# The head of a graph-attention and mixture-of-experts layer: x summed by two engines, smaller first transfers, other idle matmuls

## The chip, the cores and the metric

The kernel runs on one core of a Trainium2 chip. The core has five engines that run side by side and wait for one another through semaphores: TensorE (PE, matmuls), VectorE (DVE), ScalarE (ACT), GpSimd (POOL) and SyncE (SP, which here only issues DMAs). The metric is the device time of one execution in microseconds (us), lower is better. Of the kernel before, three runs are shown.

## The reference, cut to what matters

```python
x = x + gnn(layernorm(x))         # x is 96 x 1024, float32
x = x + ffn(layernorm(x))
# gnn: q = xn @ wq.T + bq;  k, v likewise;  q2 = q @ wiq.T + biq;  k2, v2 likewise  (all weights 1024 x 1024)
#      mask: softplus(edge_type_weights)[edge_type - 1] set at [src, dst], in order, -inf elsewhere, w[3] on an empty diagonal
#      scores = q2 k2^T / 8 + mask (16 heads of 64), softmax, times v2, then @ wo.T + bo
# ffn: router, top 2 of 8 experts, gelu(xn @ W1[e] + b1) @ W2[e] + b2, weighted sum
def layernorm(x, eps=1e-5):
    return (x - mean(x)) / sqrt(var(x) + eps)
```

Nine float32 weight matrices of 4 MB each are read once, and everything is kept in float32 precision. The change touches the first layernorm, the first four of 36 weight chunks and the preparation of the edge list.

## The kernel before, in words

Each matrix is cut into four chunks of 1 MB, in the order of the list `ORDER`. SP issues x and then the chunks one after another into a ring of eight buffers; from the ninth on it waits until the buffer is free. Every engine runs a program written out by hand, in the order of its lines, so a late wait holds up all that stands behind it on that engine.

There are two kinds of chunk. A stationary chunk (numbers 0, 1, 6, 8, ...) is used as float32: 16 matmuls, 32 passes of 96 columns in the trace, straight from the ring (L814). A split chunk (2, 3, 4, 5, 7, ...) is split for precision into a high part w_hi and a rest w_lo: ACT casts the ring buffer to w_hi in two halves (L380 and L381 for chunks 2 and 3, L385 and L386 for chunks 4 and 5), DVE subtracts w_hi from the ring to give w_lo in the same halves (L642, L636), and PE then runs three matmuls for each tile of x (L853 to L855, L837 to L840).

The first layernorm works on x transposed, `x_sb`, with the 1024 features on 128 partitions and 8 tiles, and 96 rows of x in each tile. DVE sums the eight tiles (L535), PE multiplies the sum with a matrix of 1/1024 that gives every partition the mean (L871), DVE subtracts it in two halves (L539), ACT squares (L363), DVE sums the squares (L543). Chunk 0 is multiplied with the centred x before the variance is known. Behind it PE sums the variance (L882), DVE adds epsilon (L559), POOL raises it to the power -1/2 (L340), DVE makes a diagonal of it (L561) and subtracts the high part of the centred x (`g_lo`, L672), which all split chunks need. PE turns the diagonal into a row for each partition (L886).

Beside that the edge list is prepared. A cast to bf16 of its rows (`erow_b`, L547, DVE) feeds three matmuls (L890), whose results ACT copies out (L393). Five small DVE steps (L550 to L556) give codes for POOL's twelve `dst_hot` steps (L344). POOL also fills constants at the start. ACT issues five small loads (L356 to L360): bias columns, edge columns, edge rows, and two rows broadcast to 96 partitions, `tw` with 16 bytes and `br_sb` with 32 bytes for each partition.

Before and between its first matmuls PE runs idle ones on a zeroed tile `warm`, 512 columns each: `WARM` = 8 before the mean (L867), `WARM_2` = 4 behind it (L873). The tile is zeroed by POOL (L318).

Of the kernel before, what the change touches and what calls it, by code (L numbers as in the profile page):

```python
# [5 lines left out]
ALU = mybir.AluOpType  # L6
# [7 lines left out]
P = 128  # L14
N = 96
# [42 lines left out]
WARM = 8  # L58
WARM_2 = 4
# [5 lines left out]
def gnn_ffn_kernel(nc, xT, x, weights, cols, edge_cols, edge_rows, type_weights, bo, b1, br, b2, out):  # L65
    ctx = ExitStack()
    with ctx:
# [6 lines left out]
        def sem(name):  # L74
            return ctx.enter_context(nc.semaphore(name))
# [90 lines left out]
        x_landed = sem("x_landed")  # L166
        xn_landed = sem("xn_landed")
# [6 lines left out]
        warm_ready = sem("warm_ready")  # L174
        chunk_done = sem("chunk_done")
# [124 lines left out]
        @block.sync  # L300
        def _(sp):
            sp.dma_start(x_sb[:, :, :], xT).then_inc(x_landed, 16)
            for c in range(CHUNKS):
                if c >= RING:
                    old = c - RING
                    if old in SPLIT:
                        sp.wait_ge(lo_done, SPLIT.index(old) + 1)
                    else:
                        sp.wait_ge(chunk_done, old + 1)
                sp.dma_start(ring[:, c % RING], weights[c]).then_inc(w_landed[c % RING], 16)  # L310
            for i, (lo, hi) in enumerate(OUT_PARTS):
                sp.wait_ge(res_ready, i + 1)
                sp.dma_start(out[:, lo:hi], res[:, lo:hi]).then_inc(stored, 16)
            sp.wait_ge(stored, 16 * len(OUT_PARTS))

        @block.gpsimd
        def _(pool):
            pool.memset(warm[:, :], 0.0).then_inc(warm_ready, 1)  # L318
            pool.memset(mean_w[:, :], 1.0 / D).then_inc(const_done, 1)
# [17 lines left out]
            pool.wait_ge(const_done, 8)  # L337
# [17 lines left out]
        def _(act):  # L355
            act.dma_start(cols_sb[:, :, :], cols).then_inc(cols_landed, 16)  # L356
            act.dma_start(ecol[:, :, :], edge_cols).then_inc(edges_landed, 16)
            act.dma_start(erow[:, :], edge_rows).then_inc(rows_landed, 16)
            act.dma_start(tw[:, 0, :], type_weights.to_broadcast([N, TYPES])).then_inc(small_landed, 16)
            act.dma_start(br_sb[:, :], br.to_broadcast([N, EXPERTS])).then_inc(small_landed, 16)  # L360

            act.wait_ge(centered, 2)
# [152 lines left out]
        def _(dve):  # L515
# [30 lines left out]
            dve.wait_ge(rows_landed, 16)  # L546
            dve.tensor_copy(erow_b, erow).then_inc(rows_ready, 1)  # L547

            dve.wait_ge(edges_landed, 16)
            then(dve.tensor_copy(ecol_f[:, :, :], ecol[:, :, :]))  # L550

            then(dve.tensor_scalar(code[:, :], ecol_f[:, 2, :], 0.0, float(TYPES), ALU.is_equal, ALU.mult))
            then(dve.tensor_tensor(code[:, :], code[:, :], ecol_f[:, 2, :], ALU.add))
            dve.wait_ge(const_done, 8)
            dve.tensor_tensor(code[:, :], code[:, :], weight_of_col[:, :], ALU.mult).then_inc(codes_ready, 1)
            then(dve.scalar_tensor_tensor(key_col[:, :], ecol_f[:, 0, :], float(N), ecol_f[:, 1, :],  # L556
                                          ALU.mult, ALU.add))
# [4 lines left out]
            dve.wait_ge(cols_landed, 16)  # L562
# [240 lines left out]
        def _(pe):  # L803
            def stationary_chunk(c, rhs, ready):

                landed(pe, c)
# [3 lines left out]
                for t in range(PER):  # L810
                    for kt in range(KT):
# [75 lines left out]

            pe.wait_ge(rows_ready, 1)
            for i in range(3):
                nc.tensor.matmul(aux[i][:, :], key_w[:, :], erow_b[:, 512 * i:512 * (i + 1)],  # L890
                                 start=True, stop=True).then_inc(keys_done, 1)
# [9 lines left out]
            out_split_chunk(2, g_hi, g_lo)  # L901
            out_split_chunk(3, g_hi, g_lo)
# [180 lines left out]
```

## Time and profile before

| | us |
|---|---|
| runs | 137.81, 137.68, 136.70 (median 137.68) |
| profiled execution, its own time | 137.53 |
| its span, first to last instruction | 135.7 |
| PE busy | 130.6 (96% of the span) |
| DVE, ACT, POOL busy | 102.1, 79.9, 28.3 |
| moved by DMA | 39.97 MB, 295 GB/s over the span |

The profile shows one execution. A row of the timeline gives the start and the length of an instruction or of several alike (x4 is four), both in us, and in brackets how long the engine had been idle before and for whom. A matmul's length contains its drain, so rows of PE overlap; the distance between starts is its pace. The waits name the engine whose work ended an idle time. The profiled execution's own time is 1.83 us longer than its span.

### The profile page before, as it was taken

Reading aid. Unit: us, or ns where it says so; the run is one execution under the profiler, and the core shown is the slowest. Engines: PE = TensorE matmul, PEld = TensorE weight load, DVE = VectorE, ACT = ScalarE, POOL = GpSimd, SP = SyncE. Lnnn points to the kernel's source line nnn. Section 1 sums busy time; section 2 is a strip of 40 time slices with the busy share of each in tenths; the row PEclk is TensorE's granted clock in tenths of the full one; section 3 lists DMA queues with packets and bytes.
Section 4 is the critical chain, followed back from the end, with each engine's and each line's share of the span. In section 5 each row is a group of like instructions: output and inputs, shape, how many; then the busy total and the mean of one; then the engine's idle time right before and its main releaser. Section 6 shows DMA issues by size and latency. Waiting matters only on the chain.

```text
span 135.7 us, 2195 instructions
## 1 busy us (share of the span) xinstructions
PE 130.6 (96%) x866; PEld 104.5 (77%) x866; DVE 102.1 (75%) x160; ACT 79.9 (59%) x122; POOL 28.3 (21%) x43
## 2 busy tenths in 40 slices
PE   5799999999999999999999999999999999999992
PEld 2389899788887989988988876676766787658881
DVE  0574999779842795856699958898896988988561
ACT  0340989298506106048964287989891998974600
POOL 7101999997000000000006000000000070000000
PEclk9999999999999999999999999999999999999999
DMA  4999999999999999989999999999976000000012
GB/s 128 405 276 421 427 420 427 420 420 425 413 420 423 423 425 425 386 314 398 349 255 391 420 411 425 418 340 362 372 251 266 0 5 0 0 0 0 0 40 81
DMA packets 6541, 39.97 MB, mean 295 GB/s; under 512 B 1210, under 2 KB 1402, under 8 KB 1924
## 3 DMA queue, kind: packets, MB, share of 16 engines
q1 hardware_dynamic: 5664, 38.54, 71.3%
q10 hardware_dynamic: 868, 1.31, 3.8%
q8 instruction: 7, 0.11, 0.3%
q14 instruction: 2, 0.02, 0.0%
HBM read 39.45 MB, written 0.39 MB: 294 GB/s over the span
## 4 chain that ended last, share of the span: by engine, by line
PE 91%; DMA 2%; DVE 2%; issue 2%; ACT 1%
PE acc L814 27%; PE acc L837 9%; PE acc L840 8%; PE acc L839 8%; PE stat L837 6%; PE stat L840 6%; PE stat L839 6%; DMA q<-xT 2%; PE aux L897 2%; PE aux L853 2%; PE aux L855 1%; PE aux L854 1%; PE aux L837 1%; PE aux L840 1%; PE aux L839 1%
## 5 line engine op out<-in xcount | busy, mean ns | idle before, releaser
L630 DVE TENSOR_TENSOR w_lo<-ring,w_hi 128x2048 fp32r<-128x2048 f32 x16 | 38.4, 2406 | 3.0 <-ACT w_hi L371 3.0
L371 ACT CAST w_hi<-ring 128x2048 fp32r<-128x2048 f32 x16 | 29.9, 1902 | 0.0
L636 DVE TENSOR_TENSOR w_lo<-ring,w_hi 128x1024 fp32r<-128x1024 f32 x16 | 18.9, 1228 | 1.7 <-ACT w_hi L385 1.6
L344 POOL TENSOR_SCALAR hid_all<-x_all,ecol_f,code 128x96 bf16<-128x96 f32 x12 | 19.7, 1649 | 0.0
L837 PE MATMUL acc<-w_hi,a_hi 128*96 128x512 f32 x40 | 16.2, 404 | 0.0
L840 PE MATMUL acc<-w_hi,a_lo 128*96 128x512 f32 x40 | 15.8, 394 | 0.0
L839 PE MATMUL acc<-w_lo,a_hi 128*96 128x512 f32 x40 | 15.7, 393 | 0.0
L814 PEld LDWEIGHTS acc<-q,ring 128*128 128x128 f32 x128 | 14.8, 192 | 0.2
L814 PEld LDWEIGHTS acc<-k,ring 128*128 128x128 f32 x128 | 14.8, 192 | 0.2
L814 PE MATMUL acc<-k,ring 128*128 128x96 f32 x128 | 14.9, 275 | 0.0
L814 PE MATMUL acc<-q,ring 128*128 128x96 f32 x128 | 14.9, 274 | 0.0
L837 PE MATMUL stat<-w_hi,g_hi 128*96 128x512 f32 (+1 forms) x32 | 11.9, 373 | 0.0
L840 PE MATMUL stat<-w_hi,g_lo 128*96 128x512 f32 (+1 forms) x32 | 11.7, 365 | 0.0
L839 PE MATMUL stat<-w_lo,g_hi 128*96 128x512 f32 (+1 forms) x32 | 11.7, 364 | 0.0
L385 ACT CAST w_hi<-ring 128x1024 fp32r<-128x1024 f32 x8 | 8.4, 1047 | 4.0 <-DMA ring<-weights 4.0
L349 POOL TENSOR_TENSOR x_all<-x_all,hid_all 96x1024 f32<-96x1024 f32 x1 | 2.5, 2453 | 37.8 <-DMA hid_all<-bo 37.8
L352 POOL TENSOR_TENSOR rstd_n<-rscr_n,mhalf 96x1 f32<-96x1 f32 x1 | 2.6, 2552 | 35.9 <-DVE rscr_n L760 35.9
L814 PEld LDWEIGHTS acc<-xc,ring 128*128 128x128 f32 x64 | 8.4, 212 | 0.4 <-issue 0.3
L840 PEld LDWEIGHTS acc<-w_hi,a_lo 128*96 128x96 f32 x40 | 6.5, 161 | 2.8
L837 PEld LDWEIGHTS acc<-w_hi,a_hi 128*96 128x96 f32 x40 | 6.5, 161 | 2.6
L386 ACT CAST w_hi<-ring 128x1024 fp32r<-128x1024 f32 x8 | 8.4, 1044 | 0.0
L376 ACT ACTIVATE v2n<-stat,rstd_n 96x512 f32<-96x512 f32 x3 | 2.1, 684 | 10.7 <-PE stat L840 10.6
(176 smaller groups left out, 233.3 us busy)
## 6 DMA issues: line engine op xcount, KB each, us to landing
ring<-weights SPq DMA_DIRECT2D x36, 1024.0 KB, 10.1
q<-xT SPq DMA_DIRECT2D x1, 384.0 KB, 3.3
x_all<-x ACTq DMA_DIRECT2D x1, 384.0 KB, 5.6
hid_all<-bo ACTq DMA_DIRECT2D x1, 384.0 KB, 7.3
b_all<-b ACTq DMA_DIRECT2D x1, 384.0 KB, 8.5
out<-v2n SPq DMA_DIRECT2D x1, 192.0 KB, 2.1
out<-v2n SPq DMA_DIRECT2D x2, 96.0 KB, 1.7
cols_sb<-cols ACTq DMA_DIRECT2D x1, 56.0 KB, 3.4
```

The lines of the kernel that those rows point to most:

```text
L344: last = pool.tensor_scalar(dst_hot[:, c], iota_f[:, :], ecol_f[:, 1, c:c + 1], code[:, c:c + 1], ALU.is_equal, ALU.mult)
L371: act.copy(w_hi[:, parts_of(c)], ring[:, c % RING]).then_inc(hi_done, 1)
L385: act.copy(w_hi[:, parts_of(c), 0:PER], ring[:, c % RING, 0:PER]).then_inc(early_hi, 1)
L386: act.copy(w_hi[:, parts_of(c), PER:], ring[:, c % RING, PER:]).then_inc(hi_done, 1)
L630: dve.tensor_tensor(w_lo[:, parts_of(c)], ring[:, c % RING], w_hi[:, parts_of(c)].bitcast(F32), ALU.subtract).then_inc(lo_done, 1)
L636: dve.tensor_tensor(w_lo[:, parts_of(c), part], ring[:, c % RING, part], w_hi[:, parts_of(c), part].bitcast(F32), ALU.subtract).then_inc(m ...
L814: last = nc.tensor.matmul(acc_of(c)[:, N * t:N * (t + 1)], w[:, t, kt], rhs[:, kt], start=(kt == 0), stop=(kt == KT - 1))
L837: nc.tensor.matmul(out_, hi[:, kt], w_hi[:, parts_of(c), i, first:end], start=(m != W2 and kg == 0 and i == 0), stop=False)
L839: nc.tensor.matmul(out_, hi[:, kt], w_lo[:, parts_of(c), i, first:end], start=False, stop=False)
L840: last = nc.tensor.matmul(out_, lo[:, kt], w_hi[:, parts_of(c), i, first:end], start=False, stop=(kg == 1 and i == KG - 1))
L853: nc.tensor.matmul(to, hi[:, kt], w_h[:, :, kt], start=(kt == 0), stop=False)
L897: last = nc.tensor.transpose(to[:, N * t:N * (t + 1)], rows[:, P * kt:P * (kt + 1)], ident[0:N, 0:N])
```

## The change

VectorE sums only the first five tiles of x. The last three go through PE as three matmuls with the same matrix of 1/1024, and the matmul of the sum is added to them in the same accumulator. x is loaded in two transfers, five tiles on SP's queue and three on ACT's. The mean is subtracted in four steps of two tiles in place of two of four. Chunk 0 is loaded in two halves, and PE waits for each half by itself. The five small loads leave the head of ACT's queue: three stand behind chunk 2 on SP's queue, two behind chunk 4. VectorE zeroes the warm tile. There are six idle matmuls before the mean and one behind it, where there were eight and four. The cast of the edge rows goes to POOL, and PE's three matmuls on them go behind chunk 2. DVE's five small edge steps go behind its subtractions for chunk 3.

```diff
-WARM = 8
-WARM_2 = 4
+WARM = 6
+SUM_TILES = 5
...
-            sp.dma_start(x_sb[:, :, :], xT).then_inc(x_landed, 16)
-            for c in range(CHUNKS):
+            sp.dma_start(x_sb[:, 0:SUM_TILES, :], xT[:, 0:SUM_TILES, :]).then_inc(x_landed, 16)
+            sp.dma_start(ring[:, 0, 0:PER], weights[0][:, 0:PER]).then_inc(first_landed, 16)
+            sp.dma_start(ring[:, 0, PER:KG], weights[0][:, PER:KG]).then_inc(w_landed[0], 16)
+            for c in range(1, CHUNKS):
...
+                if c == 2:
+                    sp.dma_start(cols_sb[:, :, :], cols).then_inc(cols_landed, 16)
+                    sp.dma_start(erow[:, :], edge_rows).then_inc(rows_landed, 16)
+                    sp.dma_start(ecol[:, :, :], edge_cols).then_inc(edges_landed, 16)
+                if c == 4:
+                    sp.dma_start(tw[:, 0, :], type_weights.to_broadcast([N, TYPES])).then_inc(small_landed, 16)
+                    sp.dma_start(br_sb[:, :], br.to_broadcast([N, EXPERTS])).then_inc(small_landed, 16)
...
-            pool.memset(warm[:, :], 0.0).then_inc(warm_ready, 1)
...
             pool.tensor_tensor(rstd_n[:, 0:1], rscr_n[:, 0:1], mhalf[:, :], ALU.pow).then_inc(rstd_n_ready, 1)
+
+            pool.wait_ge(rows_landed, 16)
+            pool.tensor_copy(erow_b, erow).then_inc(rows_ready, 1)
 
             pool.wait_ge(codes_ready, 1)
...
+            act.dma_start(x_sb[:, SUM_TILES:KT, :], xT[:, SUM_TILES:KT, :]).then_inc(x_rest_landed, 16)
...
+            dve.memset(warm[:, :], 0.0).then_inc(warm_ready, 1)
             dve.wait_ge(x_landed, 16)
-            dve.tensor_reduce(part[:, 0], x_sb[:, :, :].rearrange("p t n -> p n t"), axis=AX_X, op=ALU.add)\
+            dve.tensor_reduce(part[:, 0], x_sb[:, 0:SUM_TILES, :].rearrange("p t n -> p n t"), axis=AX_X, op=ALU.add)\
                 .then_inc(part_ready, 1)
             dve.wait_ge(mean_done, 1)
-            for i in range(2):
-                dve.tensor_tensor(quad(xc, i), quad(x_sb, i), stat[:, 0:N].unsqueeze(1).to_broadcast([P, KG, N]),
+            for i in range(4):
+                dve.tensor_tensor(pair_of(xc, i), pair_of(x_sb, i), stat[:, 0:N].unsqueeze(1).to_broadcast([P, PER, N]),
                                   ALU.subtract).then_inc(centered, 1)
...
             out_split_lo(2)
             out_split_lo(3)
+            edge_codes()
             dve.wait_ge(rstd_done, 1)
...
-            pe.wait_ge(const_done, 8)
+            pe.wait_ge(mean_w_ready, 1)
+            pe.wait_ge(x_rest_landed, 16)
+            for kt in range(SUM_TILES, KT):
+                nc.tensor.matmul(stat[:, 0:N], mean_w[:, :], x_sb[:, kt], start=(kt == SUM_TILES), stop=False)
             pe.wait_ge(part_ready, 1)
-            nc.tensor.matmul(stat[:, 0:N], mean_w[:, :], part[:, 0], start=True, stop=True).then_inc(mean_done, 1)
-            for i in range(WARM_2):
-                nc.tensor.matmul(acc[ACC - 1][:, :], warm[:, 0:P], warm[:, :], start=True, stop=True)
+            nc.tensor.matmul(stat[:, 0:N], mean_w[:, :], part[:, 0], start=False, stop=True).then_inc(mean_done, 1)
+            nc.tensor.matmul(acc[ACC - 1][:, :], warm[:, 0:P], warm[:, :], start=True, stop=True)
...
+            pe.wait_ge(first_landed, 16)
+            stationary_chunk(0, xc, ready_centered, second=w_landed[0])
...
+            pe.wait_ge(xc_lo, 1)
+            out_split_chunk(2, g_hi, g_lo)
             pe.wait_ge(rows_ready, 1)
```

`edge_codes` holds the five DVE steps of L550 to L556, unchanged. In the order of the instructions three places matter. The first is DVE's program from the sum of the squares to the copy of rstd. Before:

```order
L543 TENSOR_REDUCE part<-k 128x96
L547 CAST v2n<-probT 2x1536
L550 CAST ecol_f<-ecol 128x36
L552 TENSOR_SCALAR code<-ecol_f 128x12
L553 TENSOR_TENSOR code<-code,ecol_f 128x12
L555 TENSOR_TENSOR code<-code,weight_of_col 128x12
L556 SCALAR_TENSOR_TENSOR key_col<-ecol_f 128x12
L559 TENSOR_SCALAR rscr_n<-stat 96x1
L561 TENSOR_SCALAR rdiag<-ident,rstd_n 96x96
L672 TENSOR_TENSOR g_lo<-xc,g_hi 128x768
L642 TENSOR_TENSOR w_lo<-ring,w_hi 128x2x512 x4
L676 COPY rstd<-stat 128x96
```

With the change (v2n<-probT is the cast of the edge rows, code and key_col are the edge codes):

```order
L554 TENSOR_REDUCE part<-k 128x96
L570 TENSOR_SCALAR rscr_n<-stat 96x1
L572 TENSOR_SCALAR rdiag<-ident,rstd_n 96x96
L682 TENSOR_TENSOR g_lo<-xc,g_hi 128x768
L652 TENSOR_TENSOR w_lo<-ring,w_hi 128x2x512 x4
L560 CAST ecol_f<-ecol 128x36
L562 TENSOR_SCALAR code<-ecol_f 128x12
L563 TENSOR_TENSOR code<-code,ecol_f 128x12
L564 TENSOR_TENSOR code<-code,weight_of_col 128x12
L565 SCALAR_TENSOR_TENSOR key_col<-ecol_f 128x12
L687 COPY rstd<-stat 128x96
```

The cast has left this engine, and the five edge steps have moved from ahead of the variance to behind the four subtractions for chunks 2 and 3. The second place is POOL's program, where the cast arrives between the power and the twelve dst_hot steps:

```order
L347 CAST x_all<-x_all 128x96
L351 TENSOR_TENSOR rstd_n<-rscr_n,mhalf 96x1
L354 CAST v2n<-probT 2x1536
L358 TENSOR_SCALAR hid_all<-x_all,ecol_f,code 128x96 x12
```

Before, the dst_hot steps stood directly behind the power. The third place is SP's queue at its start (q<-xT is x, ring<-weights the chunks):

```order
L305 DMA q<-xT 128x480
L306 DMA ring<-weights 128x1024
L307 DMA ring<-weights 128x1024
L315 DMA ring<-weights 128x2048 x2
L317 DMA cols_sb<-cols 128x112
L318 DMA probT<-edge_rows 2x1536
L319 DMA ecol<-edge_cols 128x36
L315 DMA ring<-weights 128x2048 x2
L321 DMA tw<-type_weights 96x4
L322 DMA br_sb<-br 96x8
L315 DMA ring<-weights 128x2048 x31
```

Before, it held x as one load and 36 whole chunks, and the five small loads were the first on ACT's queue.

## Rows read from the trace of the kernel before

**Rows 1.** The page's chain of work that ended last, by engine.
```profile
PE 91%; DMA 2%; DVE 2%; issue 2%; ACT 1%
```
**Rows 2.** All waits of PE from 7 us on: in total, times, longest.
```profile
PE aux L897 <- DVE hid_all L752: 0.3, 1, 0.3
```
**Rows 3.** Timeline of PE: start, length, line, out<-in.
```profile
1.36 3.60 PE L867 MATMUL acc<-b_all 128*128 128x512 bf16 x8 [1.36 <-POOL b_all L318]
5.66 0.71 PE L871 MATMUL stat<-part,mean_w 128*128 128x96 f32 x2 [0.70 <-DVE part L535]
...
7.87 4.53 PE L814 MATMUL acc<-xc,ring 128*128 128x96 f32 x32
12.24 0.25 PE L882 MATMUL stat<-mean_w,part 128*96 128x1 f32 x2
12.36 3.79 PE L814 MATMUL acc<-xc,ring 128*128 128x96 f32 x32
15.98 0.39 PE L886 MATMUL stat<-rdiag,ones 96*128 96x96 f32 x2
...
22.78 0.40 PE L837 MATMUL stat<-w_hi,g_hi 128*96 128x512 f32 x1
```
**Rows 4.** Timeline of DVE.
```profile
4.07 1.45 DVE L535 TENSOR_REDUCE part<-q 128x96 f32<-128x768 f32 x1 [4.07 <-DMA q<-xT]
6.41 1.02 DVE L539 TENSOR_TENSOR xc<-q,stat 128x384 f32<-128x384 f32 x2 [0.90 <-PE stat L871]
...
10.60 0.17 DVE L550 CAST ecol_f<-ecol 128x36 f32<-128x36 int32 x1
...
11.30 0.16 DVE L556 SCALAR_TENSOR_TENSOR key_col<-ecol_f 128x12 f32<-128x12 f32 x1
...
13.70 0.94 DVE L672 TENSOR_TENSOR g_lo<-xc,g_hi 128x768 fp32r<-128x768 f32 x1
14.57 4.62 DVE L642 TENSOR_TENSOR w_lo<-ring,w_hi 128x1024 fp32r<-128x1024 f32 x4
19.11 0.24 DVE L676 COPY rstd<-stat 128x96 f32<-128x96 f32 x1
...
20.28 0.34 DVE L568 TENSOR_TENSOR q<-acc,rstd 128x192 f32<-128x192 f32 x1
...
20.95 4.78 DVE L636 TENSOR_TENSOR w_lo<-ring,w_hi 128x1024 fp32r<-128x1024 f32 x4
```
**Rows 5.** Timeline of ACT: the issue of tw, and the first cast of chunk 3.
```profile
2.30 0.32 ACTq L359 DMA_DIRECT2D tw<-type_weights  x1
...
15.56 1.05 ACT L380 CAST w_hi<-ring 128x1024 fp32r<-128x1024 f32 x1 [0.29 <-DMA ring<-weights]
```
**Rows 6.** Stretches: busy time (instructions) of PE, PEld, DVE, ACT, POOL; PEclk, DMA, GB/s.
```profile
7.00:10.00 3.00, 3.00 (x15) 2.62 (x14) 2.09 (x3) 1.56 (x2) 0.00 (x0) 1.00 0.94 263
10.00:13.00 3.00, 3.00 (x30) 3.00 (x30) 1.51 (x7) 0.00 (x0) 0.09 (x1) 1.00 1.00 413
```
**Rows 7.** DMA issues up to 30 us: count, size, us from issue to landing.
```profile
q<-xT SPq DMA_DIRECT2D x1, 384.0 KB, 3.3
cols_sb<-cols ACTq DMA_DIRECT2D x1, 56.0 KB, 3.4
...
tw<-type_weights ACTq DMA_DIRECT2D x1, 1.5 KB, 8.6
```
**Rows 8.** Timeline of all engines near 13 us: POOL's first dst_hot step.
```profile
13.47 6.13 POOL L344 TENSOR_SCALAR hid_all<-x_all,ecol_f,code 128x96 bf16<-128x96 f32 x1
```
**Rows 9.** Timeline of POOL: its casts, and its add of x.
```profile
3.50 0.28 POOL L335 CAST key_w<-key_w_i 2x128 bf16<-2x128 int32 x1
3.74 0.26 POOL L336 CAST x_all<-x_all 128x96 f32<-128x96 int32 x1
...
70.93 2.45 POOL L349 TENSOR_TENSOR x_all<-x_all,hid_all 96x1024 f32<-96x1024 f32 x1 [37.80 <-DMA hid_all<-bo]
```
**Rows 10.** DVE's subtractions L630 over the run: min/median/max ns, first and last start.
```profile
L630 DVE TENSOR_TENSOR w_lo<-ring,w_hi x16: 2275/2283/4224, 54.5 to 120.5; 128x2048 fp32r<-128x2048 f32 x16
```

More of the change, by code:

```diff
@@ L166, in gnn_ffn_kernel @@
         x_landed = sem("x_landed")
+        x_rest_landed = sem("x_rest_landed")
+        first_landed = sem("first_landed")
         xn_landed = sem("xn_landed")
@@ L174, in gnn_ffn_kernel @@
         warm_ready = sem("warm_ready")
+        mean_w_ready = sem("mean_w_ready")
         chunk_done = sem("chunk_done")
@@ L317, in _ @@
         def _(pool):
-            pool.memset(warm[:, :], 0.0).then_inc(warm_ready, 1)
-            pool.memset(mean_w[:, :], 1.0 / D).then_inc(const_done, 1)
+            pool.memset(mean_w[:, :], 1.0 / D).then_inc(mean_w_ready, 1)
             pool.memset(ones[:, :], 1.0).then_inc(const_done, 1)
@@ L355, in _ @@
         def _(act):
[L356 to L362, printed above, removed]
+            act.dma_start(x_sb[:, SUM_TILES:KT, :], xT[:, SUM_TILES:KT, :]).then_inc(x_rest_landed, 16)
+            act.wait_ge(centered, 4)
             act.activation(sq[:, :, :], xc[:, :, :], ACT.Square).then_inc(squared, 1)
@@ L544, in _, with edge_codes @@
                 .then_inc(sq_ready, 1)
[L546 to L557, printed above, removed]
+            def edge_codes():
+                dve.wait_ge(edges_landed, 16)
+                then(dve.tensor_copy(ecol_f[:, :, :], ecol[:, :, :]))
+                then(dve.tensor_scalar(code[:, :], ecol_f[:, 2, :], 0.0, float(TYPES), ALU.is_equal, ALU.mult))
+                then(dve.tensor_tensor(code[:, :], code[:, :], ecol_f[:, 2, :], ALU.add))
+                dve.tensor_tensor(code[:, :], code[:, :], weight_of_col[:, :], ALU.mult).then_inc(codes_ready, 1)
+                then(dve.scalar_tensor_tensor(key_col[:, :], ecol_f[:, 0, :], float(N), ecol_f[:, 1, :],
+                                              ALU.mult, ALU.add))
+            dve.wait_ge(const_done, 7)
             dve.wait_ge(var_done, 1)
@@ L674, in _ @@
             out_split_lo(3)
+            edge_codes()
             dve.wait_ge(rstd_done, 1)
             then(dve.tensor_copy(rstd[:, :], stat[:, 256:256 + N]))
+            dve.wait_ge(cols_landed, 16)
             evacuate(0)
@@ L803, in _, with stationary_chunk @@
         def _(pe):
-            def stationary_chunk(c, rhs, ready):
-                landed(pe, c)
+            def stationary_chunk(c, rhs, ready, second=None):
+                if second is None:
+                    landed(pe, c)
                 if WHOLE.index(c) >= ACC:
@@ L810, in stationary_chunk @@
                 for t in range(PER):
+                    if t == 1 and second is not None:
+                        pe.wait_ge(second, 16)
                     for kt in range(KT):
@@ L886, in _ @@
             nc.tensor.matmul(stat[:, 256:256 + N], ones[:, :], rdiag[:, :], start=True, stop=True).then_inc(rstd_done, 1)
[L888 to L891, printed above, removed]
             def natural_transposed(to, rows, i, tiles=KG):
@@ L901, in _ @@
             out_split_chunk(2, g_hi, g_lo)
+            pe.wait_ge(rows_ready, 1)
+            for i in range(3):
+                nc.tensor.matmul(aux[i][:, :], key_w[:, :], erow_b[:, 512 * i:512 * (i + 1)],
+                                 start=True, stop=True).then_inc(keys_done, 1)
             out_split_chunk(3, g_hi, g_lo)
```

9 lines of the change are left out of this document (4 added, 5 removed).

## The prediction

> **What bounds the kernel.** I read the chain of waits first. PE holds 91% of it [rows 1], and the table of waits leaves PE one wait of 0.3 us after 7 us [rows 2]. So whatever starts PE's unbroken work earlier ends the kernel earlier by as much, provided that no other engine makes PE wait afterwards. I then read PE's timeline [rows 3]: chunk 0 from 7.87 to 12.24, chunk 1 from 12.36 to 15.98, chunk 4 from 22.78. The change lies wholly ahead of chunk 4, and from there on instructions and order are the old ones. So I take **the start of chunk 4** as the measure and carry its shift to the end. Third comes DVE's timeline [rows 4]. From 13.70 to about 25.7 DVE has no idle time: g_lo, four subtractions for chunks 2 and 3, the copy of rstd, four steps that empty the accumulators, four subtractions for chunks 4 and 5. The first of these last four ends at 20.95 + 4.78/4 = 22.15, so PE's chunk 4 has only 0.6 us to spare against DVE, 0.1 of it for handing over. DVE is the second bound, close behind the first.
>
> The sum is made against the profiled execution, 137.53 us, 0.15 below the median 137.68.
>
> **The start of chunk 0.** Before: x arrives at 4.07 (3.3 after its issue [rows 7]), the sum takes 1.45 [rows 4], the matmul of the sum starts at 5.66 and ends at 6.37, four idle matmuls follow, and chunk 0 starts at 7.87 [rows 3].
> - x in two transfers. The three tiles take the place of `cols_sb` at the head of ACT's queue, which landed 3.4 after its issue, at 4.2 [rows 7]. Upper bound 4.2; lower bound 3.4, if the smaller piece came proportionally sooner. 56 KB less run beside it, at about 413 GB/s [rows 6] 0.13 us, so I take 4.07 - 0.13 = 3.9.
> - The sum of five tiles takes 1.45 x 5/8 = 0.9, to about 4.6 to 4.8. It ends before PE is through with the other three tiles, so the 0.5 us saved on DVE is hidden.
> - Three more matmuls on PE, two passes of 96 columns each. A fast pass is 3.62/32 = 0.113 (chunk 1 [rows 3]). PE is at its lower level then: eight idle matmuls of 512 columns take 3.60, about 0.43 each, which is 1.2 GHz. So a pass is 0.22, six are 1.3. From landing: 3.9 + 0.14 to start (as 5.52 to 5.66 before) + 1.3 + 0.71 for the last one = 6.05, against 6.37. The subtraction starts 0.3 us sooner.
> - The subtraction of two tiles takes about 0.35 (128x192 from PSUM [rows 4]), and chunk 0 can start at 6.1 + 0.35 + 0.05 = **6.5**. One idle matmul of 0.43 fits in that gap; the three that go held PE until 7.87. Half of chunk 0 is there by then: all of it was in use at 7.87.
> - The clock. Chunk 0 took 4.37 where chunk 1 took 3.62 for the same 32 passes: 0.75 us were lost, so 1.5 us ran at half the pace, at the 1.2 GHz level, and the level rose near 9.4, after PE had worked without a break since 5.66. The column of the granted clock shows 1.00 throughout, so I go by the pace. With the change PE works from about 1.2 on with breaks of 0.1 to 0.3 us, and I take the level to be up soon after 6.5, with 0.15 lost. Bounds: nothing lost, or the whole chunk at the lower level, 3.6 lost.
>
> Chunk 0 then ends at 6.5 + 3.62 + 0.15 = **10.25** against 12.24: PE alone would gain 2.0 us.
>
> **DVE behind it.** The variance waits for chunk 0 on PE, so DVE's stretch starts 1.46 after chunk 0 ends (12.24 to 13.70). Then g_lo 0.87, four subtractions 4.54 (14.57 to 19.11), rstd to the end of the first subtraction for chunk 4 3.04 (19.11 to 22.15), hand over 0.1: 10.0 in all. Two things join.
> - The five edge steps, 10.60 to 11.46 = 0.86. They lay in front of a wait for the variance, and now lie in the full stretch.
> - The cast of the edge rows, now on POOL. In the trace POOL's first dst_hot step takes 6.13 for 96 columns, from 13.47 to 19.60, just as long as DVE subtracts back to back [rows 8, 4]; and while POOL adds x at 70.93 for 2.45 [rows 9], one of DVE's subtractions takes 4.22 where the shortest takes 2.28 [rows 10]. The two hold each other up, each for a whole instruction. So the cast waits until DVE pauses and then holds DVE up. Its length: two casts on POOL of 128 and 96 columns take 0.28 and 0.26 [rows 9], 0.75 ns per column, so 1536 take 0.28 + 1408 x 0.75 ns = 1.3. I leave 0.1 of it for issue and put 1.2 on DVE. Bounds: nothing, if DVE is idle then; 3.4, at the pace of POOL's add (2.45/1024 = 2.4 ns per column).
>
> The Trainium skill, page "GPSIMD Engine Reference", section 3.1, puts this engine at about 2.6 cycles per element against VectorE's one. Taken at that page's word, the cast would be an estimated 3.3 us, and the sum would end near 139. The two short casts speak against that, the add speaks for it, so it is a rival below.
>
> Sum for DVE: 10.25 + 10.0 + 0.86 + 1.2 = **22.3**.
>
> **The weight stream.** Chunk 3 landed at 15.56, when ACT began to cast it [rows 5]. From 7 to 10 us the DMAs moved 263 GB/s, from 10 to 13 us 413 [rows 6]: 3 x (1 - 263/413) = 1.1 us were lost, in the stretch before `tw` landed at 2.30 + 8.6 = 10.9 [rows 7]. With `tw` behind chunk 4, chunk 3 lands at about 14.45. Cast 1.05, two subtractions 2.27, edge steps 0.86, then 3.04 and 0.1: chunk 4 not before 21.8. The other loads stay ahead of chunk 3 as before and cost nothing new. `tw` costs its 1.1 ahead of chunk 5 instead: at 2.5 us a chunk (1 MB at 413 GB/s) that one lands at 20.6, and its first half is cast and subtracted 2.3 later, when DVE has only just begun with chunk 4; without that cover PE would wait up to 1.1 at chunk 5. PE's own bound is 10.25 + 10.54 (12.24 to 22.78) = 20.8.
>
> **Costed at nothing.** SP issues six transfers more, 0.3 each [rows 5], ahead of chunks whose data move only from 11 us on; without that lead chunk 3 would be 2 us late. ACT's queue loses five issues ahead of a wait that ends after 6 us. On POOL the dst_hot steps stand behind the cast, but they wait for the edge codes anyway, and PE uses them far behind chunk 4. The keys' matmuls swap places with chunk 2's on PE; they need the cast by 10.25 + 7 = 17, else PE waits what it is later. The warm tile on DVE moves only the start of idle work.
>
> The latest of the three decides: 22.3 against 22.78, 0.45 us gained. **137.53 - 0.45 = 137.1 us.**
>
> **The rivals.**
> - *Cast hidden.* If POOL gets its turn while DVE waits for chunk 3's cast, or the cast is shorter, the stream decides: 21.8, which is 136.55; with x, the clock and the stream each a few tenths sooner, 136.0. For: DVE would wait for chunk 3 for 0.6 us if the cast took nothing.
> - *Slower: a long cast on POOL.* Place: DVE, between chunk 2's and chunk 4's subtractions; from 1.7 us of held DVE on (22.78 - 21.1), chunk 4 starts later than before. At 3.4 us it starts at 24.5, which is 139.25. For: the add's pace. Against: the slope of the two casts.
> - *The clock rises late.* Because of the small breaks, the level may rise as long after chunk 0's start as it rose after 5.66, 3.7 us. Then 1.85 us are lost, chunk 0 ends at 12.0 and chunk 4 starts at 24.0: 138.8. For: in this trace eight idle matmuls, with a break behind them, did not bring it up. Against: the breaks left are a fraction of that one's 0.7 us.
> - *The stream comes no sooner.* If the slow stretch was not `tw`'s, chunk 3 lands at 15.5, chunk 4 starts at 22.85, 137.6. The Trainium skill, page "DMA: Bandwidth & Descriptors", section Specifications, wants at least 512 bytes for line rate and says that smaller pieces are read, changed and written back. By that rule `cols_sb` and `ecol` too would hold up chunk 3, from their new place in front of it. As a mechanism here: 256 rows at `tw`'s price for 96 are 2.9 us, chunk 3 at 17.4, 139.5. Against: `cols_sb` landed 0.1 us behind x although it ran beside it [rows 7].
>
> **How the numbers follow.** Forecast 0.45 (136.7 to 137.6), cast hidden 0.28, long cast 0.10, late clock 0.10, stream no sooner 0.05, small loads at `tw`'s price 0.02. The range of 135.9 to 138.7 leaves out most of the long cast, half of the late clock, the small loads and the luckiest of the hidden casts, 0.17 together. One per cent, 1.4 us, is about what can be told from no change. Under 136.3 falls near 0.8 of the hidden cast, with the forecast's luckier starts 0.25; over 139.06 most of the long cast and some of the late clock, 0.11; within 0.64.
>
> **What would show it.** PE: the mean's matmul near 5.3 to 6.05, chunk 0 from 6.5 to 10.25, chunk 4 from 22.3 with a wait for DVE ahead of it. POOL: a cast far longer than 1.3, ending where DVE pauses, and a DVE subtraction next to it longer than 1.2. DMA: no slow stretch before 17 us, then one behind chunk 4. Wrong makes it a chunk 0 that is slow to its end, a cast above 1.9, or a chunk 3 that lands after 15.3.

## The result: slower, and TensorE's level is what decides

The changed kernel takes 139.88 us (median of 137.96, 140.47, 139.92 and 139.83), the kernel before 137.19 in the same comparison: 1.0134 times as long, 95% interval 1.0076 to 1.0192. The forecast of 137.1 and its range up to 138.7 both miss it, on the slow side. Such an interval leaves out executions more than 1.5% above the fastest of the same kernel, here 140.47, and since the spread between executions turns out to be the subject, executions are listed singly below.

The profiled execution is the fastest one, 137.96 (span 136.1). First its chain by engine, then the waits of PE from 4 to 30 us (in total, times, longest):

```profile
PE 78%; DVE 8%; DMA 7%; ACT 2%; issue 2%; SPq 1%; ACTq 0%
```

```profile
PE aux L868 <- DVE w_lo L652: 1.7, 1, 1.7
PE acc L829 <- DVE xc L550: 0.5, 1, 0.5
PE stat L852 <- DVE w_lo L646: 0.4, 1, 0.4
```

Where the kernel before had PE at 91% of the chain and one wait of 0.3 [rows 1, 2], PE now waits 1.7 us at chunk 2 (L868) and 0.4 at chunk 4 (L852). PE's timeline (start, length, line, out<-in):

```profile
1.23 2.74 PE L882 MATMUL acc<-b_all 128*128 128x512 bf16 x6 [1.23 <-DVE b_all L544]
4.22 0.95 PE L887 MATMUL stat<-q,mean_w 128*128 128x96 f32 x6 [0.25 <-DMA q<-xT]
6.13 3.81 PE L829 MATMUL acc<-xc,ring 128*128 128x96 f32 x32 [0.49 <-DVE xc L550]
15.94 0.33 PE L868 MATMUL aux<-w_hi,g_hi 128*96 128x256 f32 x1 [1.74 <-DVE w_lo L652]
23.12 0.45 PE L852 MATMUL stat<-w_hi,g_hi 128*96 128x512 f32 x1 [0.41 <-DVE w_lo L646]
```

Chunk 0 starts at 6.13 against 7.87 [rows 3] and runs at the fast pace from its first matmul on (0.112 us a pass, the 2.4 GHz level). Still chunk 4 starts at 23.12 against 22.78: 0.34 us later, and the execution is 0.43 longer than the one profiled before. The others are 2 us longer again, which this profile cannot explain. What held chunk 2 and chunk 4 here is seen on ACT, POOL and DVE (the same columns):

```profile
12.64 1.05 ACT L390 CAST w_hi<-ring 128x1024 fp32r<-128x1024 f32 x1 [4.42 <-DMA ring<-weights]
15.84 1.05 ACT L390 CAST w_hi<-ring 128x1024 fp32r<-128x1024 f32 x1 [1.22 <-DMA ring<-weights]
```

```profile
13.26 1.45 POOL L354 CAST v2n<-probT 2x1536 bf16<-2x1536 int32 x1 [2.24 <-DMA probT<-edge_rows]
```

```profile
13.71 5.57 DVE L652 TENSOR_TENSOR w_lo<-ring,w_hi 128x1024 fp32r<-128x1024 f32 x4 [1.53 <-ACT w_hi L390]
21.76 4.69 DVE L646 TENSOR_TENSOR w_lo<-ring,w_hi 128x1024 fp32r<-128x1024 f32 x4
```

Chunk 3 lands at 15.8, no sooner than before [rows 5], where 14.45 was forecast. And POOL's cast, 13.26 to 14.71, lies under the first of four subtractions that take 5.57 where they took 4.62 [rows 4]; that first one alone takes 2.08 instead of 1.21. The chain of waits of this execution goes through both:

```profile
2.64 9.97 DMA ring<-weights
...
12.64 1.06 ACT w_hi L390
...
13.71 5.57 DVE w_lo L652 x4
```

It follows the landing of chunk 2, the held subtraction and the three behind it. The third of them starts at 16.92, and chunk 3's first half is cast at 15.84 + 1.05 = 16.89: without the cast's hold the late chunk 3 would have kept it waiting as long. Neither of the two decides here by itself.

### The profile page after: what moved, and what is told of

The parts are those of the page before. It is cut to its first block, busy times and chain, and to the rows that moved or that the text cites. A ratio compares the mean times of both kernels' runs of the same rounds, so it can differ in the third digit from the quotient of the medians.

```text
span 136.1 us, 2201 instructions
## 1 busy us (share of the span) xinstructions
PE 128.8 (95%) x867; PEld 103.3 (76%) x867; DVE 100.3 (74%) x162; ACT 79.9 (59%) x122; POOL 27.8 (20%) x43
## 4 chain that ended last, share of the span: by engine, by line
PE 78%; DVE 8%; DMA 7%; ACT 2%; issue 2%; SPq 1%; ACTq 0%
PE acc L829 21%; PE acc L852 8%; PE acc L855 8%; PE acc L854 8%; DMA ring<-weights 7%; PE stat L852 7%; PE stat L855 6%; PE stat L854 6%; DVE w_lo L652 4%; PE aux L911 2%; PE aux L852 1%; PE aux L855 1%; PE aux L854 1%; PE aux L966 1%; PE aux L999 1%
## 5 line engine op out<-in xcount | busy, mean ns | idle before, releaser
L640 DVE TENSOR_TENSOR w_lo<-ring,w_hi 128x2048 fp32r<-128x2048 f32 x16 | 36.6, 2294 | 4.9 <-ACT w_hi L381 4.9
L358 POOL TENSOR_SCALAR hid_all<-x_all,ecol_f,code 128x96 bf16<-128x96 f32 x12 | 16.7, 1407 | 5.4 <-DVE code L564 5.4
L852 PE MATMUL acc<-w_hi,a_hi 128*96 128x512 f32 x40 | 16.2, 405 | 0.0
L855 PE MATMUL acc<-w_hi,a_lo 128*96 128x512 f32 x40 | 15.8, 394 | 0.0
L852 PE MATMUL stat<-w_hi,g_hi 128*96 128x512 f32 (+1 forms) x32 | 12.0, 375 | 0.4 <-DVE w_lo L646 0.4
L363 POOL TENSOR_TENSOR x_all<-x_all,hid_all 96x1024 f32<-96x1024 f32 x1 | 3.9, 3894 | 35.5 <-DMA hid_all<-bo 35.5
L852 PEld LDWEIGHTS acc<-w_hi,a_hi 128*96 128x96 f32 x40 | 6.5, 161 | 2.7
L829 PE MATMUL acc<-xc,ring 128*128 128x96 f32 x64 | 7.6, 277 | 0.6 <-DVE xc L550 0.5
```

Of the source, the lines that this page charges most:

```text
L358: last = pool.tensor_scalar(dst_hot[:, c], iota_f[:, :], ecol_f[:, 1, c:c + 1], code[:, c:c + 1], ALU.is_equal, ALU.mult)
L363: pool.tensor_tensor(x1[:, :], x1[:, :], hid[:, :], ALU.add).then_inc(xb_ready, 1)
L640: dve.tensor_tensor(w_lo[:, parts_of(c)], ring[:, c % RING], w_hi[:, parts_of(c)].bitcast(F32), ALU.subtract).then_inc(lo_done, 1)
L829: last = nc.tensor.matmul(acc_of(c)[:, N * t:N * (t + 1)], w[:, t, kt], rhs[:, kt], start=(kt == 0), stop=(kt == KT - 1))
L852: nc.tensor.matmul(out_, hi[:, kt], w_hi[:, parts_of(c), i, first:end], start=(m != W2 and kg == 0 and i == 0), stop=False)
L855: last = nc.tensor.matmul(out_, lo[:, kt], w_hi[:, parts_of(c), i, first:end], start=False, stop=(kg == 1 and i == KG - 1))
```

## Experiments on the level: the usual execution

**The changed kernel, unedited, three more times.**

> The changed kernel, nothing edited, timed again and profiled a second time. One execution took 137.96 us and was profiled: chunk 0 ran 3.81 us, wholly at the fast pace. Others took 139.8 to 139.9. Theory A (late clock): the executions fall into two groups, about 138.0 and about 139.9, by whether TensorE's level rises before chunk 0 or during it; a profiled one of the second group has a chunk 0 of 5 to 7.5 us instead of 3.8. Theory B (late weights): chunk 0 takes 3.8 in both groups, and chunk 3 lands after 17 us instead of at 15.8 in the second.

Measured: 138.53 (the profiled one), 140.45, 140.53, 139.94. Chunk 0 is 3.81 long in the profiled one, so it is of the first group. It starts at 6.75, as PE waits 1.05 us for its first half.

> The changed kernel, nothing edited, profiled a third time. Theory A (late clock): if this execution is of the group near 139.9, the level rises during chunk 0 or 1 and chunk 0 takes more than 4.5 us; if it is of the group near 138.0 to 138.5, chunk 0 takes 3.8. Theory B (late weights): chunk 0 takes 3.8 whatever the time.

> The changed kernel, nothing edited, profiled a fourth time; expected as e9_after_look: by theory A a time near 139.9 comes with a chunk 0 of more than 4.5 us, by theory B with one of 3.8 and a chunk 3 that lands after 17.

Measured: 139.90 and 140.09, chunk 0 of 6.54 and 6.76 us. Of ten executions of the changed kernel two are under 139 us, and both show a chunk 0 of 3.81. PE's timeline of the one of 139.90:

```profile
4.22 1.57 PE L887 MATMUL stat<-q,mean_w 128*128 128x96 f32 x6 [0.24 <-DMA q<-xT]
6.75 6.54 PE L829 MATMUL acc<-xc,ring 128*128 128x96 f32 x32
25.09 0.44 PE L852 MATMUL stat<-w_hi,g_hi 128*96 128x512 f32 x1 [0.30 <-DVE w_lo L646]
```

Theory A holds. The matmuls of x take 1.57 instead of 0.95 and chunk 0 takes 6.54 instead of 3.81: nearly all of it at 1.2 GHz. By the pace of the passes, 0.213 us each at first and 0.112 later, the level rose at 12.5 and 12.9 us in these two executions, at 4.4 and 4.6 in the two of the faster group. Up to 4.2 us PE's rows are alike in 137.96 and 139.90 (six idle matmuls from 1.23 and 1.24, a break of 0.25 and 0.24), so nothing that these rows show decides between the groups. Theory B falls: chunk 3 lands at 15.9 and 16.0. What a late chunk 0 does to the rest is in the chain of waits of the same execution, in order of time (start, length, what):

```profile
6.75 6.54 PE acc L829 x32
13.29 0.10 PE stat L901 x2
...
13.81 0.57 POOL rstd_n L351
14.38 0.02 issue
14.40 1.44 DVE rdiag L572
15.85 0.87 DVE g_lo L682
16.71 4.54 DVE w_lo L652 x4
21.25 0.10 DVE ecol_f L560
```

```profile
14.32 1.45 POOL L354 CAST v2n<-probT 2x1536 bf16<-2x1536 int32 x1
```

From the end of chunk 0 the chain goes through the variance on PE and the power on POOL, and from 14.40 to chunk 4 through DVE alone; no load appears in it. The making of the diagonal (L572) takes 1.44 instead of 0.27, beside POOL's cast from 14.32 to 15.77. The Trainium skill, page "SBUF — State Buffer", section "Who interferes with whom", says that the two engines share a pair of ports, and that beside a VectorE instruction in a two-port mode, such as `tensor_scalar` can enter, whoever issues first holds the pair for the whole instruction. By that rule the diagonal waits for the cast, and the trace agrees: 1.17 us.

**Fewer and more idle matmuls.** In the changed kernel:

```diff
-WARM = 6
+WARM = 1        # e2_no_idle, which also leaves out the one behind the mean
+WARM = 9        # e3_long_idle
```

> The changed kernel with one idle matmul ahead of the mean instead of six and none behind it. Theory A (late clock): the level rises late in every execution, chunk 0 takes 5.5 to 7.5 us, all executions near 139.9 or above, none near 138.0. Theory B (late weights): idle matmuls do not touch the loads, so the times spread as those of the changed kernel, 138.0 to 139.9.

> The changed kernel with nine idle matmuls ahead of the mean instead of six, so that TensorE works without a break from 1.2 us to the last of the three matmuls of x (9 x 0.43 = 3.9 at the lower level, to about 5.1). Theory A (late clock): the level is up before chunk 0 in every execution; chunk 0 starts at 6.1 to 6.8, takes 3.8, and all executions lie at 138.0 to 138.6. Theory B (late weights): no change, 138.0 to 139.9 as the changed kernel.

Measured: one idle matmul 139.21, 140.54, 140.70, 139.54, ratio to the kernel before 1.0195 (1.0127 to 1.0264), like the changed kernel itself. Nine: median 138.04, ten executions from 137.35 to 138.58, ratio 1.0038 (1.0007 to 1.0068). Chunk 0 of the two kernels, and ACT's first cast of chunk 3 with nine:

```profile
6.73 5.80 PE L829 MATMUL acc<-xc,ring 128*128 128x96 f32 x32 [0.54 <-DVE xc L550]
```

```profile
6.89 3.78 PE L829 MATMUL acc<-xc,ring 128*128 128x96 f32 x32 [0.32 <-DVE xc L550]
16.07 1.05 ACT L390 CAST w_hi<-ring 128x1024 fp32r<-128x1024 f32 x1 [0.72 <-DMA ring<-weights]
```

Three idle matmuls more take 1.9 us out of the usual execution, though they start chunk 0 no sooner; there six are as good as one. Over all profiles with six, in later experiments too, chunk 0 takes 3.81 four times and 6.54 to 6.95 four times; with nine it takes 3.78 to 3.81 in four (e3, e6, e7 and e12). What is left above the kernel before is the second matter: in e3_long_idle DVE waits 0.36 us for the cast of chunk 3, which lands at 16, and the chain runs through that landing to chunk 4.

## Experiments on the weight stream

**tw late, alone.** In the kernel before, the two broadcast loads go from ACT's queue to SP's, behind chunk 4.

```diff
-            act.dma_start(tw[:, 0, :], type_weights.to_broadcast([N, TYPES])).then_inc(small_landed, 16)   # and br_sb
+                if c == 4:
+                    sp.dma_start(tw[:, 0, :], type_weights.to_broadcast([N, TYPES])).then_inc(small_landed, 16)
```

> The kernel before, with only the two broadcast loads (tw, br_sb) moved to SP's queue behind chunk 4. Theory C (the prediction's: tw costs the stream 1.1 us wherever it runs): no slow stretch from 7 to 10 us, chunk 3 lands at 14.4 to 14.7 instead of 15.5, a slow stretch comes behind chunk 4; the time stays within 0.3 of the kernel before, since PE has no wait there. Rival D (the slow stretch is not tw's, any start of the stream has one): 263 GB/s again from 7 to 10 us, chunk 3 at 15.3 to 15.6.

Measured: 136.44, ten executions, ratio 0.9930 (0.9896 to 0.9963): faster, which neither theory had. The stretches from 7 to 10 us and behind chunk 4 (columns as in [rows 6]), and the cast of chunk 3:

```profile
7.00:10.00 3.00, 3.00 (x27) 2.79 (x26) 2.09 (x4) 1.56 (x2) 0.00 (x0) 1.00 1.01 426
16.00:17.00 1.00, 1.00 (x11) 1.00 (x10) 1.00 (x1) 0.52 (x2) 1.00 (x1) 1.00 0.09 18
```

```profile
14.46 1.05 ACT L381 CAST w_hi<-ring 128x1024 fp32r<-128x1024 f32 x1 [0.50 <-DMA ring<-weights]
```

263 GB/s have become 426, chunk 3 lands at 14.4, where the prediction had 14.45, and the slow stretch now lies behind chunk 4, 18 GB/s from 16 to 17 us. Theory C holds for the loads and rival D falls: tw's price was right, and something else in the change takes the gain away. Why the time fell too is shown in part. In this profile the level is up before chunk 0, which takes 3.78 from 7.24 on where it took 4.53 from 7.87 on [rows 3], and chunk 4 starts at 21.40, 1.4 sooner, as much as chunk 0 ends sooner. Whether the early level comes from the moved loads or by chance, no run shows; the idle matmuls are the same.

**Chunk 0 whole again.** In e3_long_idle:

```diff
-            sp.dma_start(ring[:, 0, 0:PER], weights[0][:, 0:PER]).then_inc(first_landed, 16)
-            sp.dma_start(ring[:, 0, PER:KG], weights[0][:, PER:KG]).then_inc(w_landed[0], 16)
+            sp.dma_start(ring[:, 0], weights[0]).then_inc(w_landed[0], 16)
```

> The changed kernel with nine idle matmuls (as e3_long_idle, 138.04 us) and chunk 0 loaded whole again. In the changed kernel the packets of 4096 bytes of the two halves took 0.20 us on average where their median is 0.16, and chunk 0 was complete at 7.6 to 8.4 us; with tw late and a whole chunk 0 (e4_tw_late) it was complete at 6.97. Theory E (the halves slow the start of the stream by 0.7 to 1.4 us): chunk 0 complete at 6.8 to 7.1, chunk 2 at 12.1 to 12.4, chunk 3 at 14.8 to 15.2 instead of 16.05; VectorE's subtractions for chunk 3 start about 1 us sooner and the time is 137.0 to 137.4. Rival F (x in two transfers, or the start itself, is what costs): chunk 0 again complete at 7.6 to 8.4, time 138.0.

Measured: 137.29, ten executions, ratio 1.0000 (0.9964 to 1.0035), inside theory E's 137.0 to 137.4; the interval overlaps a little with that of e3_long_idle. Nine of the ten lie at 136.87 to 137.84. The profiled one took 147.59, at a granted clock of 0.86, so its compute rows say nothing of the time; its loads land sooner than theory E had it, chunk 0 at 6.5, chunk 2 at 11.5, chunk 3 at 14.6.

**The small loads back on ACT's queue, the cast ahead of the power.**

```diff
+            act.dma_start(cols_sb[:, :, :], cols).then_inc(cols_landed, 16)         # and ecol, erow
...
+            pool.wait_ge(rows_landed, 16)
+            pool.tensor_copy(erow_b, erow).then_inc(rows_ready, 1)
             pool.wait_ge(var_out, 1)
```

> e5_whole_chunk0 with the three small loads (bias columns, edge columns, edge rows) back on ACT's queue, behind the three tiles of x, and with POOL's cast of the edge rows ahead of its power. Theory G (behind chunk 2 on SP's queue they cost the stream 0.3 to 0.7 us, and the cast holds VectorE up by 0 to 0.95): chunk 3 lands 2.5 us after chunk 2, at 14.4 to 14.7, no subtraction of VectorE is longer than 1.2, chunk 4 starts near 21.9, time 136.2 to 136.8. Rival H (the place of the small loads is indifferent): chunk 3 as in e5_whole_chunk0, time within 0.2 of it.

Measured: 136.84, ten executions, ratio 0.9974 (0.9944 to 1.0003), just above G's 136.2 to 136.8. The interval overlaps that of e5_whole_chunk0, and two things were changed at once, so it is the landings that speak against rival H, not the time. The issues of chunk 0 (its second half in e3_long_idle, the whole in this kernel: count, size, us from issue to landing), then the casts of chunks 2 and 3 in this kernel:

```profile
ring<-weights SPq DMA_DIRECT2D x1, 512.0 KB, 6.7
```

```profile
ring<-weights SPq DMA_DIRECT2D x1, 1024.0 KB, 5.5
```

```profile
12.04 1.04 ACT L387 CAST w_hi<-ring 128x1024 fp32r<-128x1024 f32 x1 [2.35 <-DMA ring<-weights]
14.52 1.05 ACT L387 CAST w_hi<-ring 128x1024 fp32r<-128x1024 f32 x1 [0.48 <-DMA ring<-weights]
```

Issued at 1.71 and 1.23, chunk 0 is complete at 8.4 in halves and at 6.7 whole. Packet by packet: in ten profiles with chunk 0 in halves its 256 packets of 4096 bytes take 0.20 to 0.23 us on average (median 0.159), in nine with a whole chunk 0 the first 128 of 8192 bytes take 0.32 to 0.33 (median 0.309). Over 16 DMA engines that is 256 x 0.22 / 16 = 3.5 us against 128 x 0.32 / 16 = 2.6, so by the packets the halves cost about 1 us of the stream. By the landings it is more: chunk 0 is complete at 7.6 to 8.8 in the ten profiles, at 6.5 to 7.2 in the four of the changed kernel with a whole one. And from chunk 2 to chunk 3 it is 2.48 us here, 3.20 in the changed kernel with the small loads between them on the same queue (2.7 to 3.2 over its profiles): they cost 0.2 to 0.7.

**Halves in another place.** In e8_tw_late_idle10 (below) chunk 1 is loaded in halves.

```diff
+                    sp.dma_start(ring[:, 1, 0:PER], weights[1][:, 0:PER]).then_inc(half_landed, 16)
+                    sp.dma_start(ring[:, 1, PER:KG], weights[1][:, PER:KG]).then_inc(w_landed[1], 16)
```

> e8_tw_late_idle10 with chunk 1 instead of chunk 0 loaded in two halves (packets of 4096 bytes behind a chunk 0 of 8192). Theory L (packets of 4096 bytes cost the stream 0.7 to 1.0 us per chunk wherever they run): chunk 1 complete 3.2 to 3.5 us after chunk 0 instead of 2.5 to 2.6. Theory M (only the first packets of the stream are slow, and halves are slow because they are the first): 2.5 to 2.7 us after chunk 0, packets of 4096 bytes at 0.16 on average. The time tells little, since PE waits for no weight there: 135.7 to 137.0.

Measured: 136.26. The issue of chunk 1's second half (at 2.19), and that of the whole chunk 1 in e8_tw_late_idle10 (at 1.72):

```profile
ring<-weights SPq DMA_DIRECT2D x1, 512.0 KB, 7.8
```

```profile
ring<-weights SPq DMA_DIRECT2D x1, 1024.0 KB, 7.8
```

It is complete at 10.0, 3.0 us behind chunk 0, against 2.6 for the whole one there and 2.5 to 2.8 over seven profiles in which both chunks are whole and tw is late, with packets at 0.204 on average. Theory M falls, and of theory L the direction holds, with a price of 0.2 to 0.5 in this one execution instead of 0.7 to 1.0: halves are slow there too, less so than at the start. The Trainium skill, page "DMA: Bandwidth & Descriptors", section "Bandwidth", has it, for loads issued from GpSimd, that a load from memory needs 1 MiB or more for three quarters of the peak rate. By that rule both halves lose against the whole chunk, and here they do.

## Experiments on VectorE's stretch

**The cast alone, and the edge steps alone.** Both in the changed kernel, with its six idle matmuls.

```diff
+            act.dma_start(erow[:, :], edge_rows).then_inc(rows_landed, 16)   # e13: in place of the one on SP
+            pool.tensor_copy(erow_b, erow).then_inc(rows_ready, 1)           # e13: ahead of the power
...
+            edge_codes()                                                     # e14: ahead of the variance
```

> The changed kernel with only the load of the edge rows moved to ACT's queue behind the three tiles of x, and POOL's cast of them ahead of its power; everything else as in the changed kernel (139.9). Theory P (VectorE's stretch decides, by the sum chunk 0's end + 10.0 + 0.9 + 1.2): without the cast's collision 1.0 to 1.2 less, 138.6 to 139.0 in the usual execution, with chunk 0 still 6.5 long. Rival Q (the loads or PE decide there): within 0.4 of 139.9.

Measured: 139.07, 138.53, 138.27, 139.14, median 138.80, as theory P said, if the other three are like the profiled one, whose chunk 0 takes 6.95 (139.07):

```profile
4.13 1.46 POOL L350 CAST v2n<-probT 2x1536 bf16<-2x1536 int32 x1 [0.61 <-DMA probT<-edge_rows]
```

```profile
14.79 0.27 DVE L572 TENSOR_SCALAR rdiag<-ident,rstd_n 96x96 f32<-96x96 f32 x1 [0.68 <-POOL rstd_n L353]
```

The cast is over long before the diagonal, which takes 0.27 again, and chunk 4 starts at 24.30, 10.71 behind the end of chunk 0 where it was 11.96. So the cast's collision is 1.2 us of the usual execution.

> The changed kernel with only the five edge steps back ahead of the variance (and the load of the edge columns on ACT's queue behind the three tiles of x, so that they are there by then). Theory P: 0.86 less, 138.9 to 139.2 in the usual execution. Rival Q: within 0.4 of 139.9.

Measured: 137.16 and 136.83, 139.48 and 139.83: two groups again, against 137.96 and 138.53, and 139.83 to 140.53, for the changed kernel. Between the medians of the groups that is 1.25 less and 0.36 less. For the usual group it is less than theory P's 0.86.

> e14_codes_early_only again, unedited, for its profile. If the level rises late (chunk 0 over 5 us): theory P has VectorE copy rstd directly behind its four subtractions and chunk 4 start 0.8 to 0.9 sooner behind chunk 0's end than in e9_after_look (11.9), 11.0 to 11.1. Rival R (with the codes there early, POOL's dst_hot steps follow the cast at once and hold VectorE up again): one of VectorE's steps between the variance and chunk 4 is longer than usual by 0.5 or more besides the one that the cast holds.

> e14_codes_early_only a third time, unedited, for its profile; expected as e15_codes_look.

Measured: 140.15, chunk 0 of 6.59 that starts only at 7.58, and 137.71, chunk 0 of 3.81. (In the second, chunk 4 starts at 22.08, but PE then waits 0.6 for ACT.) Waits of PE in the first, and its chunk 4:

```profile
PE acc L829 <- DMA ring<-weights: 0.9, 1, 0.9
PE aux L868 <- DVE w_lo L653: 0.7, 1, 0.7
```

```profile
25.48 0.39 PE L852 MATMUL stat<-w_hi,g_hi 128*96 128x512 f32 x1
```

Chunk 0 ends at 14.01, chunk 4 starts 11.47 later, 0.5 sooner behind it than in e9_after_look (11.96), and no longer waits for DVE. DVE had the first half ready at about 25.1, 11.1 behind chunk 0 as theory P says; but PE started chunk 2 late, held by the same DVE, and was itself not through sooner. So of the 0.9 of the edge steps 0.5 reached chunk 4, then PE's own order was the bound. In this execution the wait for a half of chunk 0 (0.9) ate that up. Rival R falls as it was put: no other DVE step is longer by 0.5. One takes 0.59 instead of 0.38 at 22.73 (L580), while POOL's dst_hot steps run.

**The cast on POOL with early edge steps, and on DVE.** Both from e6_small_on_act, with the edge steps ahead of the variance; in e12 the cast stands ahead of them on DVE as in the kernel before.

```diff
+            dve.tensor_copy(erow_b, erow).then_inc(rows_ready, 1)            # e12 alone, in place of POOL's
+            edge_codes()                                                     # e7 and e12
             dve.wait_ge(var_done, 1)
```

> e6_small_on_act with the five edge steps of VectorE back ahead of the variance, as in the kernel before; what is left of the change is x in two transfers, the sum on two engines, four steps of subtraction, the cast on POOL, tw and br_sb late, nine idle matmuls and one. Theory I (VectorE's stretch decides in e6_small_on_act, so the edge steps cost their 0.86): 0.5 to 0.9 below e6_small_on_act, 135.6 to 136.1. Rival J (PE or the stream decides there): within 0.2 of it.

> e7_codes_early (137.30 us) with the cast of the edge rows back on VectorE ahead of the edge steps. In e7_codes_early one edge step took 1.38 beside POOL's cast where it takes 0.17, and the variance waited behind it. Theory N (the collision with POOL's cast is what the early codes lost): all edge steps 0.17, VectorE adds epsilon at chunk 0's end + 0.4, time 136.0 to 136.6, and fewer executions over 137. Rival O (the cast on VectorE, 0.94, delays the variance as much, because the edge rows land only at 10.0): adds epsilon later than 11.9 as there, time 137.0 to 137.5.

Measured: 137.30 (ratio 0.9997, 0.9963 to 1.0031) and 136.81 (0.9947, 0.9916 to 0.9978). Theory I falls: with early edge steps the median is 0.5 above that of e6_small_on_act, not below it, though the intervals overlap. In the profiled e6_small_on_act the chain from chunk 0 to chunk 4 is PE alone, so there was nothing for DVE to gain. And in e7_codes_early the cast hits the edge steps:

```profile
10.16 1.46 POOL L345 CAST v2n<-probT 2x1536 bf16<-2x1536 int32 x1 [6.63 <-DMA probT<-edge_rows]
```

```profile
10.27 1.38 DVE L559 TENSOR_SCALAR code<-ecol_f 128x12 f32<-128x12 f32 x1
```

A step of 0.17 lies 1.38 under the cast, and the variance behind it; PE waits 0.4 for DVE at chunk 2, where it did not wait in e6_small_on_act. With the cast on DVE no step is held, but 136.81 is above the 136.0 to 136.6 of theory N and below rival O's 137.0 to 137.5. DVE adds epsilon at 11.94, 1.1 behind the end of chunk 0: the cast and the edge steps stand ahead of it and follow the sum of the squares, which ends at 10.26, without a gap. The edge rows, there at 9.95, are not what it waits for; in this rival O is wrong too.

## A version that beats both

The kernel before with tw and br_sb late and ten idle matmuls, and the same with the two loads later still:

```diff
-WARM = 8
+WARM = 10
...
+                if c == 4:        # e8_tw_late_idle10;  c == 7 in e17_tw_later
+                    sp.dma_start(tw[:, 0, :], type_weights.to_broadcast([N, TYPES])).then_inc(small_landed, 16)
```

> The kernel before with tw and br_sb behind chunk 4 (e4_tw_late, 136.44 us, 135.92 to 138.04) and ten idle matmuls ahead of the mean instead of eight, which close the break of 0.7 to 1.1 us ahead of the matmul of the sum (1.36 + 10 x 0.43 = 5.7). Theory A (late clock in some executions): all executions in the faster group, 135.9 to 136.3, and the spread under 0.5. Rival K (the break has no part in it): the same spread as e4_tw_late, up to 138.0.

> e8_tw_late_idle10 (136.49 us, 135.73 to 136.89) with tw and br_sb behind chunk 7 instead of chunk 4, where ScalarE needs them only near 29 us. If tw's stretch behind chunk 4 still costs PE something at chunk 5, chunk 5 is complete at 19.4 to 20.7 instead of 20.7 to 21.9 and the median falls to 135.7 to 136.1. If it is covered there, as the prediction had it, the median stays at 136.4 to 136.6.

Measured: 136.49 (135.73 to 136.89), ratio 0.9922 (0.9890 to 0.9954), and 136.20 (135.73 to 136.29), ratio 0.9894 (0.9829 to 0.9958). Neither expectation is met cleanly. In e8 the spread is 1.2: none of its ten executions is over 136.9, where one of e4_tw_late's was at 138.04, but the medians are alike. In e17 the median falls by 0.3 with overlapping intervals, and chunk 5 lands at 20.6 where it lands at 20.7 in e8, so whether tw behind chunk 4 still cost anything stays open. In e8's profile chunk 4 starts at 21.20, 1.6 sooner than before, with no wait of PE between 4 and 30 us. All of the 1.6 is there when chunk 0 ends (10.66 against 12.24), with the level up before its first pass. With chunk 3 at its old 15.56 the gain would have ended near 15.56 + 1.05 + 2.27 + 3.04 + 0.1 = 22.0, an estimate from [rows 4, 5]; by that it takes the early level and the early chunk 3 together. Against the changed kernel that is 3.4 to 3.7 us less, with x loaded in one piece, summed by DVE alone and subtracted in two steps. The early start that the change prepares runs into chunk 0's own landing: PE waits 1.3 us for it in e7_codes_early (whole, 7.2) and 0.9 to 1.3 in four of eight profiles with halves and six idle matmuls.

## Why the prediction was wrong, point by point

- **The clock: the step that failed.** The prediction put the loss in chunk 0 at 0.15, and the end of chunk 0 at 10.25. In the usual execution chunk 0 loses 2.7 (6.54 against 3.81) and ends at 13.13, later than the kernel before's 12.24 although it starts 1.1 sooner. The rival *the clock rises late* had this loss, but was given 0.10 where by their times eight executions of ten show it, and lost 1.85 where 2.7 were lost, because it copied the 3.7 us of one profile [rows 3]. That profile was itself one outcome of several: with the same idle matmuls chunk 0 takes 3.78 in e4_tw_late. The idle matmuls that the change takes out were counted as a gain alone.
- **The start of chunk 0.** x's first five tiles landed at 3.9 as forecast, the other three at 4.1. Chunk 0 starts at 6.75 where 6.5 was forecast (6.13 with an early level). The half pace of x's matmuls and the mean was in the forecast; what was not is the 0.2 for the three tiles, and that the one idle matmul left behind the mean holds PE to 6.64. That half of chunk 0 is there by 6.5 missed in the four profiles in which PE waits for it.
- **DVE behind it.** 10.0 + 0.86 + 1.2 = 12.06 were forecast from chunk 0's end to chunk 4; measured 11.96 (13.13 to 25.09). The cast took 1.45 (forecast 1.3, with 3.3 and 3.4 as its longer estimates) and held DVE 1.17; the rivals *long cast* and *cast hidden* fall. The collision was expected between the subtractions; in the usual execution it was at the diagonal. That the sum fits to 0.1 is partly luck, as the hold came at another place.
- **The weight stream: a second miss.** The mechanism was right for tw, and e4_tw_late shows its 14.45. But chunk 3 lands at 15.8 to 16.2: the halves of chunk 0, which the prediction did not cost at all, take about 1.0 by their packets, and the small loads behind chunk 2, costed at nothing new, 0.2 to 0.7. So chunk 3 comes as late as in the rival *the stream comes no sooner*, but that rival's reason, a slow stretch that is not tw's, is refuted by e4_tw_late, and the small loads are far from the 2.9 at tw's price. In the rare execution with an early level (137.96) this decides together with the cast; it is hidden behind DVE in the usual one.
- **The sum made again.** Against the kernel before chunk 0 ends 0.9 later, the cast adds 1.2 and the edge steps 0.9; 0.6 were to spare: 2.4. Measured 25.09 - 22.78 = 2.3 at chunk 4, and 139.90 - 137.53 = 2.4 in time.
- **What held.** The start of chunk 4 is the right measure: from it to the execution's own time there are 114.75 to 114.84 us in the kernel before and in all four profiles of the changed one.

What stays open is why the level rises so differently between executions of one kernel, and which feature of TensorE's first 4 us it answers to: the break of 0.24, the narrow matmuls of x, or the length of the idle stretch. e3_long_idle changed the first and the last together.

## What to carry to other kernels

Idle matmuls are part of the path that they seem to wait beside: count what the work behind them costs at the lower level, and time many executions, since one profile shows one outcome of several. A transfer cut in two so that work can start sooner is paid for by every transfer behind it, so ask which landing is late next. A step moved to an idle engine is not free when the two engines hold each other up, as POOL's cast and a VectorE step do here (1.17 us).

## What was not expected of the hardware

The level rose at 4.4, 4.6, 12.5 and 12.9 us in four executions of the same kernel. 4096-byte packets took 0.20 to 0.23 us on average where 8192-byte ones took 0.32 to 0.33, though their medians, 0.159 and 0.309, are almost one to two.
